# Second mixing stage of a decoder layer: the second tile of exponentials turned between denominators and numerators, layer-norm normalisations one slot later

## The chip, the cores and the metric

The kernel runs on one core of one Trainium2 chip. Five engines work beside one another, each with its own instruction stream: TensorE (PE in the profile; its weight loads are PEld), VectorE (DVE), ScalarE (ACT), GpSimd (POOL) and SyncE (SP), which only issues DMAs in this stage. The metric is the device time of one execution in microseconds, the median of several runs. A difference of about 0.2% (7 us) is what the measurement can tell from none.

## The reference, cut to what matters

A decoder layer on x of shape (4, 1024, 512) in float32: self-attention, a cross "attention-free" mixing with its own feed-forward net, and a quantised feed-forward net. The change touches only the second half of the mixing:

```python
ek = jnp.exp(k - max_k)
ew = jnp.exp(w - max_w)                      # w is zero where |t - j| >= 128
num = jnp.einsum('tj,bjd->btd', ew, ek * v)
den = jnp.einsum('tj,bjd->btd', ew, ek)
y = jax.nn.sigmoid(q) * num / den
attn = y @ wo + bo
a = _layer_norm(attn + emb, gamma, beta)
```

## The kernel before, in words

The layer is a chain of stages with a barrier between them; `mix_out` (L1399 to L1834) is the one the change touches. It computes `a` above from exponentials that the stage before left in DRAM, transposed (`ek_cols`, `ekv_cols`).

**Tiling.** There are four batches, the *blocks* b = 0..3, and each has 1024 tokens, eight tiles of 128. A *slot* is one pass of the loop `for s in range(TB)` in the function `body` that each engine has; block and slot together walk over 32 token tiles. Since w is zero away from the diagonal, tile s needs only the exponentials of the tiles s-1, s and s+1, and a rank-one remainder that is one more product with summed tiles. Every product is made of float32r high and low parts (hi·hi, lo·hi, hi·lo), so a full slot has 1 + 9 products of 512 columns for the denominators, as many for the numerators, and 12 for the product with `wo`; the first and last slot of a block (s = 0 and 7) have only 1 + 6 each for denominators and numerators. Blocks run through `sequences` (L1477): block 0 and block 3 are unrolled, 1 and 2 are one hardware loop.

**TensorE's order in a slot** (`body`, L1688). `turn_y` (L1637): y of tile s-2 transposed into PSUM. `turn_e(*ahead, 0)` (L1619): first kind of exponentials (ek) of tile s+2 transposed. `weigh` "den" and `weigh` "num" (L1652, L1658). `turn_e(*ahead, 1)`: second kind (ek·v) of tile s+2. In the last slot of a block `turn_sums` (L1628). `out_product` of tile s-2 (L1681). Both kinds of exponentials pass through the same PSUM bank `turned[:, 1]`, so `turn_e` waits until ScalarE has read the one before. Denominators, numerators and out products take four PSUM banks in turn (`free_bank`): the denominators of slot s+1 take the bank of the out product of slot s-1, and start when VectorE has read it, in its `residual` of slot s. The out product waits for the low part of its turned y (`y_lo_ready`).

**ScalarE** rounds the turned y (`round_y`, L1728) and copies and rounds the turned exponentials (`round_e`, L1715 and L1716). Before its first slot is over it also rounds `wo`.

**VectorE's order in a slot** (`body`, L1815). `split_y` of tile s-2 (L1762), which releases the out product; `divide` of tile s (L1770, L1773 the reciprocal, L1776 the product that gives y); in the last slot of a block `split_sums` (L1758); `residual` of tile s-3 (L1788 adds `emb` to the out product and frees its bank, L1790 takes statistics). When four tiles, a *half*, are there, `residual` also aggregates the statistics (L1795), computes an inverse root in 14 small instructions (L114 to L119), and **normalises the four tiles** of the half (L1802). For the first half (h = 0) of a block this falls in slot 6, for the second (h = 1) in slot 2 of the next block. The very last half takes `finish_last` (L1808, L1812) in its place.

**GpSimd's order in a slot**: `split_e` for both kinds of exponentials of tile s+2 (L1567, their low part, `e_lo_ready`, for which the denominators of the next slot wait), and then, in some slots, `scale_and_shift` of normalised tiles (L1575 and L1577, two instructions of 512 columns for a tile; with the fourth tile of a half the half is stored, L1581) or `widen_sums` (L1560). Where it scales which tiles is written out by hand: half 0 in slots 7 and 0, half 1 in slots 3 and 4, two tiles each.

**SyncE** loads exponentials four tiles ahead (`load_block`, after both kinds of the tile before were turned), and `expq` and `emb` rows (`load_rows`, L1519 and L1521, after denominators and out products four slots back were read).

## Time and profile before

| | |
|---|---|
| median of 3 runs | 3494.24 us (3490.68 to 3495.98) |
| profiled execution | 3493.09 us |
| span of its trace | 3491.2 us |
| mean granted TensorE clock | 0.964 of full |
| TensorE busy (whole kernel) | 3155.4 us, 90% of the span |
| VectorE / ScalarE / GpSimd busy | 2342.3 / 1767.5 / 1170.5 us |
| `mix_out`: first turn of exponentials to last store issued | 1921.33 to 2267.68 us |

A timeline row reads: start in us from the start of the span, duration in us, engine, source line, operation, tile written <- tiles read, partitions x elements, and xN where N instructions that follow one another are merged. In square brackets stands how long the engine was idle just before the row, and whose end released it. A matmul's duration is longer than the time until the next one starts, since matmuls overlap; the pace is the distance of starts. For TensorE, 512 columns at the full granted clock of 2.4 GHz start 0.23 us apart in this stage, and at 1.2 GHz 0.43 us apart.

### The profile page before, as it was taken

How to read it: one execution, taken by the hardware profiler on the slowest of the kernel's cores; microseconds unless marked ns; L12 is line 12 of the kernel's file. 1: busy time of each engine (PE TensorE's matmuls, PEld its weight loads, DVE VectorE, ACT ScalarE, POOL GpSimd, SP SyncE). 2: the span in 40 equal slices, each digit the busy share in tenths (PEclk: the TensorE clock that was granted, in tenths of full speed). 3: DMA queues.
4: the chain of work that ended last, by engine and by line, in shares of the span. 5: the costliest groups of instructions: out<-in, count | busy, mean ns of one | idle time of the engine just before them, and what ended most of it. 6: DMA issues, size and time to landing. Idle time of an engine off the chain costs nothing. (4 is left out here: it accounts for less than half of the span.)

```text
span 3491.2 us, 57104 instructions
## 1 busy us (share of the span) xinstructions
PE 3155.4 (90%) x19208; PEld 2283.6 (65%) x19234; DVE 2342.3 (67%) x4197; ACT 1767.5 (51%) x3130; POOL 1170.5 (34%) x901
## 2 busy tenths in 40 slices
PE   6998899999999999879997899779999999768887
PEld 5777566666666666557775677568888888534443
DVE  5562788888888888645553688835544444589996
ACT  3331788888888888722222322132222222176662
POOL 2343411221122113144432355411111110068886
PEclk9999999999999999989999899989999999899999
DMA  6764321222122112266543644241111110301111
GB/s 216 245 240 165 97 63 57 78 74 61 57 84 69 61 57 87 70 212 220 203 177 125 177 127 135 81 152 40 43 42 42 43 43 31 109 23 33 61 49 67
DMA packets 239351, 350.53 MB, mean 100 GB/s; under 512 B 31792, under 2 KB 129104, under 8 KB 239184
## 3 DMA queue, kind: packets, MB, share of 16 engines
q1 hardware_dynamic: 208256, 290.41, 26.0%
q0 software_dynamic: 8912, 32.82, 2.8%
q10 hardware_dynamic: 22016, 25.17, 2.0%
q8 instruction: 93, 1.52, 0.2%
q14 instruction: 74, 0.61, 0.1%
HBM read 210.68 MB, written 137.64 MB: 100 GB/s over the span
## 5 line engine op out<-in xcount | busy, mean ns | idle before, releaser
L887 DVE CUSTOM_DVE_ANT_0 attend_scores<-attend_scores,attend_bias_table 128x1024 f32<-128x1024 f32 x512 | 630.5, 1232 | 165.5 <-PE attend_scores L741 154.8
L814 ACT ACTIVATE attend_probs<-attend_scores,attend_neg_max 128x1024 f32<-128x1024 f32 x512 | 571.3, 1116 | 141.8 <-DVE attend_neg_max L887 132.0
L753 PE MATMUL attend_turned<-ident,attend_probs 128*128 128x128 f32 x4096 | 556.9, 275 | 12.4 <-DVE attend_probsT L895 12.3
L753 PEld LDWEIGHTS attend_turned<-ident,attend_probs 128*128 128x128 f32 x4096 | 472.5, 140 | 121.1 <-DVE attend_probsT L895 31.2
L741 PE MATMUL attend_scores<-attend_k_stack,attend_q_stack 96*128 96x512 f32 x1024 | 372.9, 446 | 19.1 <-DMA attend_q_stack<-qk_parts 16.0
L822 ACT COPY attend_probsT<-attend_turned 128x512 f32<-128x512 f32 x640 | 359.1, 583 | 24.6 <-PE attend_turned L753 23.0
L2209 DVE TENSOR_TENSOR cross_ffn_h_lo<-cross_ffn_hidden,cross_ffn_h_hi 128x512 fp32r<-128x512 f32 x128 | 95.9, 754 | 351.2 <-ACT cross_ffn_h_hi L2107 350.6
L703 POOL TENSOR_TENSOR attend_out_parts<-attend_out_full,attend_out_parts 128x256 fp32r<-128x256 f32 x64 | 46.5, 727 | 847.6 <-ACT attend_out_parts L829 847.6
L768 PE MATMUL attend_out_acc<-attend_probsT,attend_v_in 128*32 128x256 f32 x4096 | 312.9, 389 | 0.7 <-DVE attend_out_full L905 0.7
L741 PEld LDWEIGHTS attend_scores<-attend_k_stack,attend_q_stack 96*128 96x128 f32 x1024 | 153.9, 189 | 176.4 <-issue 154.7
L895 DVE COPY attend_probsT<-attend_turned 128x512 f32<-128x512 f32 x384 | 263.6, 686 | 1.0 <-PE attend_turned L753 1.0
L2104 ACT ACTIVATE cross_ffn_hidden<-cross_ffn_h_acc,cross_ffn_b_cols 128x512 f32<-128x512 f32 x128 | 88.2, 689 | 261.6 <-PE cross_ffn_h_acc L2021 242.7
L697 POOL TENSOR_TENSOR attend_bias_table<-attend_neg_distance,attend_slope_now 128x1920 f32<-128x1920 f32 x64 | 214.8, 3387 | 1.4 <-POOL attend_slope_now L689 0.2
L2380 POOL TENSOR_TENSOR quantised_ffn_conv<-quantised_ffn_conv,quantised_ffn_right_tap 128x512 f32<-128x512 f32 x128 | 177.9, 1390 | 98.0 <-DVE quantised_ffn_conv L2551 98.0
L2032 PE MATMUL cross_ffn_out_acc<-cross_ffn_w_hi,cross_ffn_h_hi 128*128 128x512 f32 x512 | 203.8, 398 | 4.4 <-DVE cross_ffn_h_lo L2209 4.4
L2019 PE MATMUL cross_ffn_h_acc<-cross_ffn_aT_hi,cross_ffn_w_hi 128*128 128x512 f32 x512 | 200.6, 392 | 5.2 <-issue 5.2
L2107 ACT CAST cross_ffn_h_hi<-cross_ffn_hidden 128x512 fp32r<-128x512 f32 x128 | 79.6, 622 | 238.8 <-PE cross_ffn_out_acc L2034 237.8
L2020 PE MATMUL cross_ffn_h_acc<-cross_ffn_aT_hi,cross_ffn_w_lo 128*128 128x512 f32 x512 | 200.2, 391 | 0.0
L2021 PE MATMUL cross_ffn_h_acc<-cross_ffn_aT_lo,cross_ffn_w_hi 128*128 128x512 f32 x512 | 200.1, 391 | 0.0
L2033 PE MATMUL cross_ffn_out_acc<-cross_ffn_w_lo,cross_ffn_h_hi 128*128 128x512 f32 x512 | 199.6, 390 | 0.0
L2034 PE MATMUL cross_ffn_out_acc<-cross_ffn_w_hi,cross_ffn_h_lo 128*128 128x512 f32 x512 | 199.6, 390 | 0.0
L2386 POOL TENSOR_TENSOR quantised_ffn_h_scaled<-quantised_ffn_h,quantised_ffn_scale_row 128x512 f32<-128x512 f32 x128 | 163.0, 1276 | 12.9 <-ACT quantised_ffn_scale_row L2522 8.2
(294 smaller groups left out, 6648.6 us busy)
## 6 DMA issues: line engine op xcount, KB each, us to landing
qk_parts<-qkv_qk_out SPq DMA_DIRECT2D x64, 512.0 KB, 3.2
attend_k_stack<-qk_parts SPq DMA_DIRECT2D x192, 128.0 KB, 2.5
attend_q_stack<-qk_parts SPq DMA_DIRECT2D x192, 128.0 KB, 2.7
qkv_wq_raw<-L_ffn_w POOLq DMA_DIRECT2D x16, 1024.0 KB, 7.8
o_parts<-attend_out_parts ACTq DMA_DIRECT2D x64, 256.0 KB, 2.5
carried_o_in<-o_parts SPq DMA_DIRECT2D x32, 512.0 KB, 6.1
qkv_x_in<-x SPq DMA_DIRECT2D x8, 1024.0 KB, 6.0
v_rows<-qkv_v_out SPq DMA_DIRECT2D x32, 256.0 KB, 3.4
```

The source lines that it names most:

```text
L697: pool.tensor_tensor(bias_table[:, h], neg_distance[:, :], slope_now[:, h:h + 1].to_broadcast([P, SPAN]), ALU.mult).then_inc(table_ready, 1)
L741: last = pe.matmul(scores[:, i % 2, k * HALF:(k + 1) * HALF], q_stack[:, h, queries], k_stack[:, h, k * HALF:(k + 1) * HALF], start=True, ...
L753: last = pe.transpose(turned[:, x, c], probs[:, i % 2, k * P:(k + 1) * P], ident[:, :])
L768: last = pe.matmul(out_acc[rows, 0:QG], v_in[:, c, rows], probsT[:, (qg - 1) % 2, c, h], start=(c == 0), stop=(c == TB - 1))
L814: act.activation(probs[:, i % 2], scores[:, i % 2], ACT.Exp, bias=neg_max[:, i % 4:i % 4 + 1], scale=-1.0, accum_out=den[:, qg % 2, j, h:h ...
L822: act.copy(probsT[:, qg % 2, x * HB:(x + 1) * HB, h, j * P:(j + 1) * P], turned[:, x]).then_inc(copied[x], 1)
L887: dve.tensor_tensor_reduce(scores[:, i % 2], scores[:, i % 2], bias_table[:, h, at:at + T], -1.0, BIG, ALU.add, ALU.min, neg_max[:, i % 4: ...
L895: dve.tensor_copy(probsT[:, qg % 2, HB:TB, h, j * P:(j + 1) * P], turned[:, 1]).then_inc(copied[1], 1)
L2019: pe.matmul(out, w1_hi[:, c, cols], aT_hi[:, c], start=c == 0, stop=False)
L2020: pe.matmul(out, w1_lo[:, c, cols], aT_hi[:, c], start=False, stop=False)
L2021: last = pe.matmul(out, w1_hi[:, c, cols], aT_lo[:, c], start=False, stop=c == KB - 1)
L2032: pe.matmul(out_acc[:, t], hi, w2_hi[:, j], start=j == 0, stop=False)
```

## The change

Three things. TensorE turns the second kind of exponentials after the denominators and not after the numerators. VectorE's normalisations leave `residual` and become `normalise(h)`, called one slot later, after `divide` and ahead of `split_sums` and `residual`: half 0 in slot 7, half 1 in slot 3 of the next block. GpSimd scales and shifts half 0 in slots 0 and 1 of the next block, half 1 in slots 4 and 5, and widens the sums in slot 6 in place of 5; for the last block all four tiles of half 0 come after the slots.

```diff
@@ GpSimd, body
-                        if s == 0 and not first:
-                            scale_and_shift(b - 1, 0, range(2, HT))
-                        if s in (3, 4) and not first:
-                            scale_and_shift(b - 1, 1, range(2 * (s - 3), 2 * (s - 2)))
-                        if s == 5 and more:
+                        if s in (0, 1) and not first:
+                            scale_and_shift(b - 1, 0, range(2 * s, 2 * s + 2))
+                        if s in (4, 5) and not first:
+                            scale_and_shift(b - 1, 1, range(2 * (s - 4), 2 * (s - 3)))
+                        if s == 6 and more:
                             widen_sums(b + 1)
-                        if s == 7:
-                            scale_and_shift(b, 0, range(2))
@@ GpSimd, after the slots
-                scale_and_shift(B - 1, 0, range(2, HT))
+                scale_and_shift(B - 1, 0, range(HT))
@@ TensorE, body
-                        for kind in ("den", "num"):
-                            weigh(b, s, kind)
+                        weigh(b, s, "den")
                         if ahead:
                             turn_e(*ahead, 1)
+                        weigh(b, s, "num")
                         if more and s == TB - 1:
                             turn_sums(b + 1)
@@ VectorE
                         if isinstance(i, int) and i == N // P - 1:
                             finish_last(h)
-                        else:
-                            for j in range(HT):
-                                dve.tensor_scalar(z[:, h, j], z[:, h, j], moments[:, j, 0:1], rstd[:, j:j + 1],
-                                                  ALU.subtract, ALU.mult).then_inc(norm_ready, 1)
+
+                def normalise(h):
+
+                    for j in range(HT):
+                        dve.tensor_scalar(z[:, h, j], z[:, h, j], moments[:, j, 0:1], rstd[:, j:j + 1],
+                                          ALU.subtract, ALU.mult).then_inc(norm_ready, 1)
@@ VectorE, body
                         divide(b, s)
+                        if s == HT + LAG + 1:
+                            normalise(0)
+                        if s == LAG + 1 and not first:
+                            normalise(1)
                         if more and s == TB - 1:
                             split_sums(b + 1)
```

## Rows read from the trace of the kernel before

**Rows 1.** Waits of the stage, 1925 to 2270: engine line <- releaser: us, times, longest.
```profile
PE mix_out_acc L1681 <- DVE mix_out_yT_lo L1762: 25.0, 9, 4.9
PE mix_out_acc L1652 <- DVE mix_out_z L1788: 6.1, 5, 1.5
```
**Rows 2.** Timeline, PE: block 2, slot 3, and the start of slot 4.
```profile
2115.91 0.60 PE L1637 MATMUL mix_out_turned<-ident,mix_out_y 128*128 128x128 f32 x4
...
2119.11 0.40 PE L1652 MATMUL mix_out_acc<-mix_out_sums,mix_out_e_stack 96*128 96x512 f32 x1
...
2121.43 0.60 PE L1619 MATMUL mix_out_turned<-ident,mix_out_cols_in 128*128 128x128 f32 x4
2123.66 0.50 PE L1681 MATMUL mix_out_acc<-mix_out_w_hi,mix_out_yT_hi 128*128 128x512 f32 x1 [1.63 <-DVE mix_out_yT_lo L1762]
...
2126.56 0.60 PE L1637 MATMUL mix_out_turned<-ident,mix_out_y 128*128 128x128 f32 x4
...
2128.97 0.50 PE L1652 MATMUL mix_out_acc<-mix_out_sums,mix_out_e_stack 96*128 96x512 f32 x1 [1.37 <-DVE mix_out_z L1788]
```
**Rows 3.** Timeline, DVE: the same second half (block 2, slots 2 and 3).
```profile
2118.44 1.22 DVE L118 TENSOR_TENSOR mix_out_nt_square<-mix_out_nt_square,mix_out_nt_half 128x4 f32<-128x4 f32 x1
2119.69 0.16 DVE L119 SCALAR_TENSOR_TENSOR mix_out_rstd<-mix_out_nt_square,mix_out_rstd 128x4 f32<-128x4 f32 x1
...
2121.09 1.91 DVE L1802 TENSOR_SCALAR mix_out_z<-mix_out_z,mix_out_moments,mix_out_rstd 128x512 f32<-128x512 f32 x4
2122.92 0.68 DVE L1762 TENSOR_TENSOR mix_out_yT_lo<-mix_out_turned,mix_out_yT_hi 128x512 fp32r<-128x512 f32 x1
...
2128.23 0.68 DVE L1788 TENSOR_TENSOR mix_out_z<-mix_out_acc,mix_out_emb_in 128x512 f32<-128x512 f32 x1
```
**Rows 4.** Timeline, POOL and ACT: the same slot, both splits and the rounding before.
```profile
2118.34 1.29 POOL L1567 TENSOR_TENSOR mix_out_e_lo<-mix_out_e_full,mix_out_e_hi 128x512 fp32r<-128x512 f32 x1 [2.52 <-ACT mix_out_e_hi L1716]
2123.28 1.28 POOL L1567 TENSOR_TENSOR mix_out_e_lo<-mix_out_e_full,mix_out_e_hi 128x512 fp32r<-128x512 f32 x1 [3.65 <-ACT mix_out_e_hi L1716]
...
2117.61 0.59 ACT L1716 CAST mix_out_e_hi<-mix_out_turned 128x512 fp32r<-128x512 f32 x1
```
**Rows 5.** Timeline, DVE and PE: a first half (block 1, slot 7, block 2, slot 0).
```profile
2080.35 3.85 DVE L1802 TENSOR_SCALAR mix_out_z<-mix_out_z,mix_out_moments,mix_out_rstd 128x512 f32<-128x512 f32 x4
...
2084.85 0.50 PE L1681 MATMUL mix_out_acc<-mix_out_w_hi,mix_out_yT_hi 128*128 128x512 f32 x1 [3.98 <-DVE mix_out_yT_lo L1762]
...
2089.30 0.60 PE L1637 MATMUL mix_out_turned<-ident,mix_out_y 128*128 128x128 f32 x4
...
2091.79 0.47 PE L1652 MATMUL mix_out_acc<-mix_out_sums,mix_out_e_stack 96*128 96x512 f32 x1 [1.46 <-DVE mix_out_z L1788]
```
**Rows 6.** Timeline, PE: out products after waits of 1.86 and 4.12 us.
```profile
2044.46 0.50 PE L1681 MATMUL mix_out_acc<-mix_out_w_hi,mix_out_yT_hi 128*128 128x512 f32 x1 [1.86 <-DVE mix_out_yT_lo L1762]
...
2048.91 0.60 PE L1637 MATMUL mix_out_turned<-ident,mix_out_y 128*128 128x128 f32 x4
...
2005.40 0.79 PE L1681 MATMUL mix_out_acc<-mix_out_w_hi,mix_out_yT_hi 128*128 128x512 f32 x1 [4.12 <-DVE mix_out_yT_lo L1762]
...
2010.69 0.61 PE L1637 MATMUL mix_out_turned<-ident,mix_out_y 128*128 128x128 f32 x4
```
**Rows 7.** Timeline, PE, POOL and DVE: block 0, slots 1 and 2.
```profile
1951.12 0.47 PE L1652 MATMUL mix_out_acc<-mix_out_sums,mix_out_e_stack 96*128 96x512 f32 x1 [2.33 <-POOL mix_out_e_lo L1567]
...
1957.76 0.47 PE L1681 MATMUL mix_out_acc<-mix_out_w_hi,mix_out_yT_hi 128*128 128x512 f32 x1
...
1947.86 4.35 POOL L1567 TENSOR_TENSOR mix_out_e_lo<-mix_out_e_full,mix_out_e_hi 128x512 fp32r<-128x512 f32 x2 [6.03 <-ACT mix_out_e_hi L1716]
...
1954.47 0.68 DVE L1762 TENSOR_TENSOR mix_out_yT_lo<-mix_out_turned,mix_out_yT_hi 128x512 fp32r<-128x512 f32 x1
```
**Rows 8.** Timeline, PE and DVE: the last first half, block 3, slot 7 and after.
```profile
2242.13 0.80 PE L1681 MATMUL mix_out_acc<-mix_out_w_hi,mix_out_yT_hi 128*128 128x512 f32 x1 [4.93 <-DVE mix_out_yT_lo L1762]
...
2248.12 0.69 DVE L1762 TENSOR_TENSOR mix_out_yT_lo<-mix_out_turned,mix_out_yT_hi 128x512 fp32r<-128x512 f32 x1
```

## The prediction, as made before the result was known

> **What bounds the kernel now.** The page gives TensorE 90% of the span and the granted clock 0.964; the change touches one stage of some 346 us, so I read that stage. The first view is its waits [rows 1]. TensorE is held by VectorE: 25.0 us before the out product, for the low part of the turned y, and 6.1 us before the denominators, for the read that frees the bank. The timeline says where. In slot 3 of block 2 [rows 2] the slot starts at 2115.91, its numerators at 2119.11, the turn of the second kind at 2121.43; then TensorE waits 1.63 us, the out product takes 2.90 us (2123.66 to 2126.56), and it waits again 1.37 us for the bank. An unhindered slot is 3.20 + 2.32 + 0.36 + 2.90 = 8.8 us. VectorE's side [rows 3] shows why: the inverse root ends and the normalisation begins at 2121.09, then come the split of y (2122.92), the division, and at 2128.23 the read that frees the bank. Those follow one another without a gap, so **VectorE's chain decides when slot 4's denominators start**, at 2128.97, wherever TensorE lost its time before. There are seven such half ends: three second halves, three first halves inside [rows 5], and one first half at the stage's end [rows 8]. In the inner first half the chain takes 2091.79 - 2080.35 = 11.4 us.
>
> **The change, part by part.**
>
> *The normalisation moved.* It goes from ahead of split and division to behind them, but stays ahead of the read of the out product. Its four instructions have left the place where the out product waits for them and stay in front of the read for which the denominators wait. The number of VectorE instructions between the inverse root and that read is the same, and none was idle there, so the chain is no shorter: gain 0 at the denominators. What does change is where TensorE idles. In the second half the split now starts at 2121.09, the out product 0.74 us later, at about 2121.9, which is when TensorE comes to it; the slot ends near 2124.9, the next denominators could start near 2125.7, and wait until 2128.97 or later. **Two waits of 1.63 and 1.37 us become one of over 3 us**; the inner first half's 3.98 and 1.46 us become about 1.4 and some 6.
>
> *The clock.* At 1.63 us of waiting the out product ran at 2.4 GHz (2.90 us) [rows 2]. After 1.86 us it took 2048.91 - 2044.46 = 4.45, after 3.98 us 2089.30 - 2084.85 = 4.45, after 4.12 us 5.29 us [rows 5, 6]: part or all of its products started 0.43 us apart, the 1.2 GHz level. These falls lose 1.55, 1.55 and 2.39 us, a mean of 1.8. Before, they cost nothing: they lay inside the time in which VectorE's chain had to finish anyway. After, the long wait stands right before denominators and numerators, on which VectorE's next division and all that follows hang, and TensorE is the bound again from there (VectorE idles in an ordinary slot). So each is paid. 7 waits x 1.8 = **+12.6 us**; ends 7 x 0 (the clock stays up) and 7 x 2.4 = 16.8. I take the mean, since the new waits are as long as these or longer (the one at the end of the stage has 4.93 us already [rows 8]).
>
> *GpSimd beside VectorE.* One step of the inverse root took 1.22 us where its neighbour took 0.16 [rows 3]; it started at 2118.44, inside GpSimd's split of 2118.34 to 2119.63 [rows 4], and ended with it. Four normalisations took 1.91 us where GpSimd was idle, and 3.85 us where it split and scaled [rows 3, 5]. So an instruction of VectorE on on-chip operands that meets one of GpSimd's loses about 1.0 us. The earlier turn brings the second split 2.32 us forward, from 2123.28 to 2120.96 [rows 4]: it now meets the last steps of the inverse root, which end at 2121.09. In an inner first half the denominators are 0.7 us shorter, so the split comes earlier still: met, +1.0. In second halves it is a matter of 0.1 us: 0 or 1.0, I take 0.6. The moved normalisation starts, in the second half, at 2128.23 - 1.83 = 2126.4, and the next slot's first split 2.43 us after that slot's start (as 2118.34 - 2115.91), at 2127.3: met once, +1.0 where it was 0. In the inner first half it is met once and no more by the scaling, which now comes later: 2 meetings become 1, -1.0, against the +1.0. Second halves 3 x (1.0 + 0.6) = **+4.8 us** (ends 0 and 6.0); inner first halves 0 (ends -3 and +3). At the last first half there are no splits: the waits for the out product go from 4.93 to about 1.2, the normalisation of four tiles beside the scaling costs the same in its new place, and the next split of y stays at 2248.12 [rows 8]: 0, beyond its clock term.
>
> *The turn between denominators and numerators.* Same instructions, same changes between transposes and products: 0 for itself. It needs the first kind rounded: ScalarE ends that at 2117.61 + 0.59 = 2118.20, and the denominators end at 2119.11 [rows 4, 2]: 0.9 us in hand, 0.2 in the short slots of a block. If late there, up to 0.3 x 7 = +2.1. Numerators come 0.4 us later, under the reciprocal, hidden; the loads that wait for both turns are issued 2.3 us sooner, into queues that have time. **One place gains**: in block 0 the second split of slot 1 got caught in the split of `wo` and held the denominators of slot 2 for 2.33 us [rows 7]. Turned before the numerators, it is done by then. The slot then goes on until the out product, which needs the split of y at 1954.47, plus 0.74 = 1955.2 instead of 1957.76: **-2.5 us** (ends 0 and -2.6).
>
> *GpSimd's pairs and the widening.* Work 0. A pair of tiles is four instructions of 1.3 us behind two splits of 1.3: 7.8 of 8.8 us, so a slot's splits may start late but end before the next slot's denominators. Half 0 is stored about a slot before VectorE writes its buffer again in slot 3, half 1 about a slot before slot 7; if that cover went, VectorE would wait inside the chain and each us would count. Widening in slot 6 is still ahead of the turn of the sums in slot 7. The four tiles at the end (10.4 us from about 2244) are stored before the last store's issue at 2267.7.
>
> **The sum.** 12.6 + 4.8 + 0 - 2.5 = +14.9 us. The profiled execution took 3493.1 us, 1.15 under the median 3494.24 and inside its spread: 3508.0.
>
> **A page's rule beside it.** The clock in these rows fell only after waits of 1.86 us and more, and held after the 1.37 us wait that had two groups of transposes (0.8 us) in front of it [rows 2]. The Trainium skill (TensorE: Matmul & The Clock Gate, Part 4: PE-mode transpose) says that transposes do not count as TensorE activity in the same way. By that, the shorter waits of the first halves, about 1.4 us before the out product behind a turn of exponentials and of sums, could cost a fall as well. By that rule the trace disagrees at 1.37 + 0.8.
>
> **Rivals.**
> A. *The clock does not charge for the merged wait*, staying up or recovering before work that counts. For: at 1.63 it held. Against: three of three longer ones fell. Sum without 12.6: +2.3, 3495.4. Chance 0.19.
> B. *The normalisation fills idle time* (faster). Place: between division and read in slots 3 and 7. In an ordinary slot VectorE idles about 1.9 us; if the inverse root ended that much earlier in the slot, the 1.85 us of normalisation would fall out of the chain at six half ends, waits would stay under 1.8 us and the clock up: -11.1 - 2.5 = -13.6, 3479.5. It decides once VectorE has over 1.8 us idle between the inverse root and the read; against it, [rows 3] leave no gap. Chance 0.13.
> C. *Shorter waits cost a fall too*, the mechanism that the rule above describes: four first halves more, 4 x 1.8 = +7.2, 3515.2. Chance 0.08.
> D. *The earlier turn stalls TensorE* and the split is not earlier: the gain of 2.5 goes and 2.1 is added: +19.5 with the rest, 3512.6. Chance 0.05.
>
> **How the numbers follow.** The forecast has 0.55, C and D stand with it on the slower side: 0.68. About 0.2% (7 us) is what a measurement of this kernel tells from no change. A lies within it, and so would a forecast whose falls are nearly all short, which the forecast's share hardly reaches; B holds nearly all of faster. Faster 0.14, same 0.19, slower 0.67. The forecast's own terms go from +2 to +21; the range runs from 3489 (between A and B, with the spread of runs below A) to 3516.
>
> **What the changed profile would show.** Right: waits before L1681 down from 25.0 to some 10 us, waits before L1652 on L1788 up from 6.1 to 25 or more, six of them 3.5 us or longer; products of L1658 at 0.43 us apart after them; four normalisations of 2.8 us in slots 3 and 7; no wait of 2.33 us at 1951. Wrong: denominators of slots 4 and 0 starting sooner after the slot before than now (B), or the same with products 0.23 us apart (A).

## The result, and the profile after

The changed kernel takes 3509.85 us (median of 6 runs, 3505.41 to 3512.21) where the kernel before takes 3495.11 (6 runs beside it, 3490.68 to 3496.28): 1.0041 times as long, 95% interval 1.0030 to 1.0053, or 14.7 us slower. Its profiled execution took 3509.41 us, 16.3 more than that of before, and the stage `mix_out`, from the first turn of exponentials to the last store issued, went from 346.35 to 363.28 us (1923.12 to 2286.40), +16.9. The whole difference of the two profiled executions lies in the stage. In what follows a stage length is always between these two points of a profiled execution.

The busy line of the page of the changed kernel:

```profile
PE 3158.7 (90%) x19234; PEld 2289.1 (65%) x19234; DVE 2348.7 (67%) x4197; ACT 1767.4 (50%) x3130; POOL 1167.6 (33%) x901
```

The page of before has the same busy times within 7 us, so a share of busy time shows nothing here. The waits do. In the changed kernel the lines are two lower than before (L1650 for L1652, L1679 for L1681, L1760 for L1762, L1786 for L1788). Waits of the stage, the same view as [rows 1]:

```profile
PE mix_out_acc L1650 <- DVE mix_out_z L1786: 29.5, 6, 5.8
...
PE mix_out_acc L1679 <- DVE mix_out_yT_lo L1760: 16.9, 9, 6.8
```

The wait of the denominators for the read of the out product went from 6.1 to 29.5 us, in six waits. The wait for the split of y went from 25.0 to 16.9; 6.8 of that is one wait at the end of the stage. The timeline of TensorE, block 2, slots 3 and 4, answers to [rows 2]:

```profile
2123.76 0.60 PE L1635 MATMUL mix_out_turned<-ident,mix_out_y 128*128 128x128 f32 x4
...
2129.73 0.43 PE L1679 MATMUL mix_out_acc<-mix_out_w_hi,mix_out_yT_hi 128*128 128x512 f32 x1
...
2132.57 0.60 PE L1635 MATMUL mix_out_turned<-ident,mix_out_y 128*128 128x128 f32 x4
...
2137.74 0.79 PE L1650 MATMUL mix_out_acc<-mix_out_sums,mix_out_e_stack 96*128 96x512 f32 x1 [4.14 <-DVE mix_out_z L1786]
2138.33 0.63 PE L1656 MATMUL mix_out_acc<-mix_out_e_hi,mix_out_ewT_hi 128*128 128x512 f32 x1
2138.76 0.63 PE L1656 MATMUL mix_out_acc<-mix_out_e_hi,mix_out_ewT_lo 128*128 128x512 f32 x1
```

Slot 3 is unhindered now (2132.57 - 2123.76 = 8.81 us), the out product comes with no wait, and slot 4 begins with 4.14 us of waiting. Then products start 0.43 us apart, the 1.2 GHz level, up to the turn at 2142.17; the slot lasts 15.63 us (to 2148.20). VectorE in the same stretch, answering to [rows 3]:

```profile
2126.29 1.22 DVE L118 TENSOR_TENSOR mix_out_nt_square<-mix_out_nt_square,mix_out_nt_half 128x4 f32<-128x4 f32 x1
...
2128.92 0.69 DVE L1760 TENSOR_TENSOR mix_out_yT_lo<-mix_out_turned,mix_out_yT_hi 128x512 fp32r<-128x512 f32 x1
...
2134.24 2.85 DVE L1802 TENSOR_SCALAR mix_out_z<-mix_out_z,mix_out_moments,mix_out_rstd 128x512 f32<-128x512 f32 x4
2137.01 0.68 DVE L1786 TENSOR_TENSOR mix_out_z<-mix_out_acc,mix_out_emb_in 128x512 f32<-128x512 f32 x1
...
2142.41 0.69 DVE L1768 SCALAR_TENSOR_TENSOR mix_out_recip<-mix_out_expq_in,mix_out_acc 128x512 f32<-128x512 f32 x1 [3.41 <-PE mix_out_acc L1656]
```

Nothing idles between the inverse root and the read at 2137.01. The four normalisations take 2.85 us instead of 1.91, and behind the slow denominators it is VectorE that waits, 3.41 us at 2142.41. Here VectorE waits for products at the slower clock: the fall is paid. GpSimd, which stretches the normalisation:

```profile
2128.82 1.29 POOL L1567 TENSOR_TENSOR mix_out_e_lo<-mix_out_e_full,mix_out_e_hi 128x512 fp32r<-128x512 f32 x1 [1.33 <-ACT mix_out_e_hi L1714]
2135.00 1.34 POOL L1567 TENSOR_TENSOR mix_out_e_lo<-mix_out_e_full,mix_out_e_hi 128x512 fp32r<-128x512 f32 x1 [4.90 <-ACT mix_out_e_hi L1714]
```

The split of 2135.00 lies inside the normalisation of 2134.24 to 2137.09. The second split, at 2128.82, comes earlier as foreseen and just touches the end of the inverse root; in blocks 1 and 3 it met one more of the root's steps. In a first half (block 0 to block 1) TensorE shows the other pattern, answering to [rows 5, 6]:

```profile
2002.97 0.50 PE L1679 MATMUL mix_out_acc<-mix_out_w_hi,mix_out_yT_hi 128*128 128x512 f32 x1 [1.41 <-DVE mix_out_yT_lo L1760]
...
2005.87 0.60 PE L1635 MATMUL mix_out_turned<-ident,mix_out_y 128*128 128x128 f32 x4
...
2012.67 0.76 PE L1650 MATMUL mix_out_acc<-mix_out_sums,mix_out_e_stack 96*128 96x512 f32 x1 [5.77 <-DVE mix_out_z L1786]
...
2021.15 0.60 PE L1635 MATMUL mix_out_turned<-ident,mix_out_y 128*128 128x128 f32 x4
```

The out product after 1.41 us of waiting ran at the full clock (2005.87 - 2002.97 = 2.90 us); the denominators after 5.77 us did not, and the slot took 15.28 us. An unhindered slot 0 is 7.38 us by estimate: 8.77 us, the length of most full slots, less six products of 0.23. One with a wait and no fall is some 0.2 longer than the two together (in e9 below 9.69 = 7.38 + 2.08 + 0.23), so 13.36 would have done at the full clock: 1.9 us are the clock's.

### The profile page after: what moved, and what is told of

Same layout as the page of the kernel before. It is cut to its first block and busy times, and to the rows that moved or that the text cites. A ratio compares the mean times of both kernels' runs of the same rounds, so it can differ in the third digit from the quotient of the medians.

```text
span 3507.5 us, 57137 instructions
## 1 busy us (share of the span) xinstructions
PE 3158.7 (90%) x19234; PEld 2289.1 (65%) x19234; DVE 2348.7 (67%) x4197; ACT 1767.4 (50%) x3130; POOL 1167.6 (33%) x901
```

## The experiments

"Before" and "after" below mean the two kernels; ratios are against the kernel before, run on the same chip. The "idle products" of two kernels write to a PSUM bank that holds nothing then and nobody reads; they add work and leave the outputs as they are.

### e1: the turn alone

Before, with the order of TensorE alone changed: denominators, turn of the second kind, numerators.

```diff
-                        for kind in ("den", "num"):
-                            weigh(b, s, kind)
+                        weigh(b, s, "den")
                         if ahead:
                             turn_e(*ahead, 1)
+                        weigh(b, s, "num")
```

> The kernel before with the first part alone: the second kind of exponentials turned between denominators and numerators; normalisations and scaling where they were. Theory (chain and clock): the start of block 0 gains 2.5 us; GpSimd's second split now meets the inverse root, so the two chains to the freed bank grow by 1.0 us in three first halves and by 0.6 us on average in three second halves; the longer waits before the out products bring falls of the clock, which lie inside VectorE's chain and cost nothing. Sum -2.5 + 3.0 + 1.8 = +2.3 us against before, about 3497. Inverse roots of 5.2 us from aggregation to the next instruction in place of 4.2. Rival (the turn is the whole gain and meetings of GpSimd and VectorE cost nothing): -2.5 us, about 3492.5.

Measured: 3504.79 us (3501.24 to 3511.26), ratio 1.0027 [1.0016, 1.0037]; stage 356.75, +10.4. A miss. VectorE in the second half of block 1 shows the reason:

```profile
2039.90 1.22 DVE L118 TENSOR_TENSOR mix_out_nt_square<-mix_out_nt_square,mix_out_nt_half 128x4 f32<-128x4 f32 x1
...
2042.59 1.16 DVE L119 SCALAR_TENSOR_TENSOR mix_out_rstd<-mix_out_nt_square,mix_out_rstd 128x4 f32<-128x4 f32 x1
2043.78 3.81 DVE L1802 TENSOR_SCALAR mix_out_z<-mix_out_z,mix_out_moments,mix_out_rstd 128x512 f32<-128x512 f32 x4
```

and GpSimd beside it:

```profile
2042.44 1.28 POOL L1567 TENSOR_TENSOR mix_out_e_lo<-mix_out_e_full,mix_out_e_hi 128x512 fp32r<-128x512 f32 x1 [1.34 <-ACT mix_out_e_hi L1716]
2044.41 1.50 POOL L1575 TENSOR_TENSOR mix_out_z<-mix_out_z,mix_out_gamma_row 128x512 f32<-128x512 f32 x1 [0.68 <-DVE mix_out_z L1802]
2045.98 1.32 POOL L1577 TENSOR_TENSOR mix_out_z<-mix_out_z,mix_out_beta_row 128x512 f32<-128x512 f32 x1
```

The second split is over before the normalisation, so GpSimd takes the first normalised tile at once and scales it while VectorE is normalising the others: 3.8 us instead of 1.9. The inverse root is met twice (1.22 and 1.16). Block 3 shows the same; in block 2 the second split began inside the last step of the root and ran beside the normalisation too, which took 4.70 us, and the root was met once. Three second halves at about (1.0 + 1.9) and three first halves at 1.0, less the 2.5 us at the start, make 3 x 2.9 + 3.0 - 2.5 = +9.2 of the 10.4; the start gave 2.1 here, and the rest of the difference is not explained. The later scaling of the whole change is thus no mere tidying: it takes GpSimd out of the way of the earlier turn (e5).

### e2: everything but the turn

After, with TensorE's order put back.

```diff
-                        weigh(b, s, "den")
+                        for kind in ("den", "num"):
+                            weigh(b, s, kind)
                         if ahead:
                             turn_e(*ahead, 1)
-                        weigh(b, s, "num")
```

> The changed kernel with the turn put back behind the numerators: normalisations one slot later and ahead of the read, GpSimd in pairs. Theory (chain and clock): nothing gained at the start; second halves pay one meeting of the moved normalisation (1.0) and the clock (1.9), first halves save one meeting (1.0) and pay the clock (2.2), the end pays the clock (1.8): 3 x 2.9 + 3 x 1.2 + 1.8 = +14.1 us against before, about 3509; six waits of 3 us or more before the denominators. Rival (it is the turn between denominators and numerators that costs): near 0, about 3495.

Measured: 3508.33 us (3502.04 to 3509.22), ratio 1.0035 [1.0023, 1.0048]; stage 358.36, +12.0. The six waits before the denominators are those of after (5.78, 4.14, 5.76, 4.14, 5.58, 4.13 us) and the six normalisations before them take 2.85 us: the moved normalisation, with the later scaling and without the turn, brings the merged wait, the fall of the clock and its meeting with a split. The wait at the start is there again (2.32 us, 2.33 in [rows 7]), so it is the turn that removes it. The profiled execution was the fastest of the five, 3502.04 us.

### e3: the normalisation one place further, behind the read

After, with the calls of `normalise` moved behind `residual`.

```diff
                         divide(b, s)
-                        if s == HT + LAG + 1:
-                            normalise(0)
-                        if s == LAG + 1 and not first:
-                            normalise(1)
...
                             residual(b, s - LAG - 1)
+                        if s == HT + LAG + 1:
+                            normalise(0)
+                        if s == LAG + 1 and not first:
+                            normalise(1)
```

> The changed kernel with the four normalisations called behind the residual and not ahead of it, all else the same. Theory (the freed bank decides, and the clock follows the long wait): VectorE reads the out product 2.85 us sooner at six half ends, the denominators start that much sooner, of which about 1 us is given back in the slot after, where the division comes late; the waits fall to 1 to 3 us and most falls of the clock with them (2.0 each). 6 x 3.9 = 23 us less than the changed kernel: about 3487, 8 us less than before. The last first half is unchanged. Rival (VectorE's total work in the two slots decides, wherever the normalisation stands): no difference from the changed kernel, about 3510.

Measured: 3486.38 us (3482.97 to 3488.98), ratio 0.9974 [0.9963, 0.9985]; stage 338.81, -7.5. This is the experiment that isolates the place: the whole change is in it, and only the order of the four normalisations and what followed them, the read above all, is another. TensorE's first denominators of blocks 1 and 2:

```profile
2011.59 0.47 PE L1650 MATMUL mix_out_acc<-mix_out_sums,mix_out_e_stack 96*128 96x512 f32 x1 [3.00 <-DVE mix_out_z L1786]
...
2089.18 0.47 PE L1650 MATMUL mix_out_acc<-mix_out_sums,mix_out_e_stack 96*128 96x512 f32 x1 [3.00 <-DVE mix_out_z L1786]
```

The waits fell by about the length of the normalisation, from 5.77 to 3.00 and from 4.14 to 1.37 us. Behind two of the three first halves 0.66 and 0.81 us come back as a wait one slot later; the rest lies in VectorE's idle time. The clock fell after one of the six waits where it had fallen after all six. That is Rival B's mechanism, with the normalisation in another place.

### e4: after, with TensorE busy in the wait

Fourteen idle products before the denominators of slot 4, twenty-two before the next-to-last out product.

```diff
+                def idle_products(n):
+                    for _ in range(n):
+                        pe.matmul(sum_acc[:, 0], w_hi[:, 0, 0:P], w_hi[:, 0], start=True, stop=True)
...
+                        if s == HT and not first:
+                            idle_products(14)
                         weigh(b, s, "den")
...
+                    if s == TB:
+                        idle_products(22)
                     out_product(B - 1, s)
```

> The changed kernel with products added that nobody reads (into the bank of the turned sums, free at that time): 14 ahead of the denominators of slot 4 in blocks 1 to 3, 22 ahead of the out product of the last block's tile 6. At 0.23 us apart they take 3.3 and 5.1 us of waits of 4.1 and 6.8 us and do no other work. Theory (the fall of the clock after the long wait is charged in full): the work after those four waits runs at 2.4 GHz and gives back 1.6, 2.5, 1.6 and 1.8 us, 7.5 us less than the changed kernel, about 3502; the three first halves are untouched. Rival (the clock's fall is covered by VectorE, and the time comes from the chain alone): no difference, about 3510.

Measured: 3504.88 us (3499.25 to 3513.32), ratio 1.0029 [1.0020, 1.0037]; stage 355.98. Against after that is -5.0 us in the medians, where about -7.5 was expected, and the two intervals overlap, so the times alone do not settle it; the slots do. TensorE in block 1:

```profile
2046.85 3.46 PE L1640 MATMUL mix_out_sum_acc<-mix_out_w_hi 128*128 128x512 f32 x14
2051.26 0.50 PE L1654 MATMUL mix_out_acc<-mix_out_sums,mix_out_e_stack 96*128 96x512 f32 x1 [0.95 <-DVE mix_out_z L1794]
```

The three slots 4 last 13.21, 13.21 and 13.22 us instead of 14.72, 15.63 and 14.74: -1.5, -2.4 and -1.5. The denominators begin when VectorE lets them, as before, but at the full clock. So 3.5 us of useless products in the wait make the slot shorter, and 5.4 us of the loss in these three slots is the clock. The missing part is at the end of the stage: there 1.88 us of waiting stayed behind the idle products (2256.42), and eight products of the out product started 0.39 to 0.43 us apart all the same. The profiled stage is 7.3 us shorter than after's and so looks better than it is: in slots 0, which this kernel leaves alone, its falls happened to be 1.3 us shorter in sum, and 0.6 us lie before the first turn of y.

### e5: the change without the moved normalisation

```diff
-                def normalise(h):
-
-                    for j in range(HT):
...
+                        else:
+                            for j in range(HT):
+                                dve.tensor_scalar(z[:, h, j], z[:, h, j], moments[:, j, 0:1], rstd[:, j:j + 1],
+                                                  ALU.subtract, ALU.mult).then_inc(norm_ready, 1)
```

> The change without the moved normalisations: the turn between denominators and numerators, and GpSimd's scaling a slot later in pairs, but the normalisations in their old place, right behind the inverse root. The run with the turn alone came to +9.7 us where +2.3 was expected; its normalisations of second halves took 3.8 us, since GpSimd, with its second split already done, went on to scale beside them. Theory: it is the scaling beside the normalisation that cost 1.9 us in each second half, and the same in first halves; with the scaling a slot later they take 1.9 us. Against before: start -2.5, first halves 3 x (1.0 - 1.9), second halves 3 x 0.6 (the inverse root met twice in two of three), end 0: -3.4 us, about 3492. Rival (the turn itself costs, through the splits that meet the inverse root or in another way): as with the turn alone, about 3504.

Measured: 3491.80 us (3488.63 to 3497.43), ratio 0.9994 [0.9985, 1.0004]; stage 344.9, -1.5. Turn and later scaling together cost nothing: no difference that can be told from none. With the normalisations moved as well the stage is 18 us longer than this one. The slowdown is the moved normalisation's.

### e6: after, with no split beside the normalisation

GpSimd's first split of slots 4 and 0 waits until the four tiles are normalised.

```diff
                         ahead = block_ahead(b, s, more)
+                        if s in (0, HT) and not first:
+                            pool.wait_ge(norm_ready, ((b - 1) * 2 + (1 if s else 0) + 1) * HT)
```

> The changed kernel, with one wait more on GpSimd: in slots 4 and 0 it starts the first split of exponentials only when the half's four normalisations are done. Theory (GpSimd's split beside the moved normalisation holds VectorE for 1.0 us, and that lies in the chain to the freed bank): the six inner normalisations take 1.9 in place of 2.85 us and the denominators after them start 0.95 us sooner: -5.7 us against the changed kernel, about 3504. Rival (the 2.85 us is VectorE's own, or GpSimd's late split costs as much elsewhere): no difference, about 3510.

Measured: 3502.70 us (3498.20 to 3505.35), ratio 1.0019 [1.0010, 1.0028]; stage 356.0, -7.3 against after, where -5.7 was expected. VectorE in block 1:

```profile
2046.83 1.91 DVE L1804 TENSOR_SCALAR mix_out_z<-mix_out_z,mix_out_moments,mix_out_rstd 128x512 f32<-128x512 f32 x4
```

With GpSimd held, the normalisations take 1.91 us and the waits before the denominators are 0.95 us shorter each (4.83 and 3.19 us): 6 x 0.95 = 5.7. The rest is about what the clock took in one slot: it stayed up after one of the three waits of slots 4 (3.19 us, block 1; the slot lasted 12.23 us, the other two 13.68 and 13.79).

### e7: before, with TensorE busy in its waits

The counterpart of e4: six idle products ahead of the out product of slot 3, eighteen in slot 7 of the last block, in the kernel before.

```diff
+                        if s == HT - 1 and not first:
+                            idle_products(6)
+                        if s == TB - 1 and not more:
+                            idle_products(18)
                         if not (first and s < LAG):
```

> The kernel before with products that nobody reads ahead of the out product: 6 in slot 3 of blocks 1 to 3 (waits of 1.6 to 1.9 us), 18 in slot 7 of block 3 (wait of 4.9 us). Theory (before the change the clock's falls in these slots lay inside VectorE's chain and cost nothing): the out products after them run at 2.4 GHz, the denominators of slot 4 start no sooner, time within 1 us of before, 3495. Rival (a fall costs the same wherever it is): 1.6 + 1.8 us less, about 3491.6.

Measured: 3494.48 us (3491.83 to 3500.77), ratio 0.9999 [0.9989, 1.0009]; stage 347.73, +1.4. TensorE in block 2, against [rows 2]:

```profile
2126.26 0.50 PE L1685 MATMUL mix_out_acc<-mix_out_w_hi,mix_out_yT_hi 128*128 128x512 f32 x1 [0.24 <-DVE mix_out_yT_lo L1770]
...
2131.57 0.50 PE L1656 MATMUL mix_out_acc<-mix_out_sums,mix_out_e_stack 96*128 96x512 f32 x1 [1.37 <-DVE mix_out_z L1796]
```

In block 1, where the clock had fallen after 1.86 us [rows 6], slot 3 is now 10.88 us long instead of 12.43, and slot 4 is 10.40 instead of 8.84, by its wait for the read: 1.55 us gained and 1.56 given back. Here a fall of the clock costs nothing, since VectorE's chain is the longer one. This shows the prediction's distinction from the side of before, as e4 does from the side of after, but on one fall: in blocks 2 and 3 the clock had not fallen in slot 3 (waits of 1.63 and 1.72 us). At the end of the last block the idle products took the fall away too (the slot lasted 12.05 us instead of 13.83), but the next out product still came only with its split of y, now after 3.12 us of waiting instead of 1.40, and the clock fell there: that slot took 8.10 us instead of 4.90, and the stage is 1.4 us longer.

### e8: inverse root and normalisation spread over slots

After, with the root's last six steps moved into slots 3 and 7, between the split of y and the division, and the normalisation to the same place in slots 4 and 0.

```diff
-                        rsqrt(dve, moments[:, :, 1], rstd[:, :], nt_half[:, :], nt_square[:, :], stat_step, s0 + 2 * HT)
...
+                            inverse_root(b, h, 0, HALF_STEPS)
...
+                        if s == TB - 1:
+                            inverse_root(b, 0, HALF_STEPS, RSQRT_STEPS)
+                        if s == HT - 1 and not first:
+                            inverse_root(b - 1, 1, HALF_STEPS, RSQRT_STEPS)
+                        if s == 0 and not first:
+                            normalise(0)
+                        if s == HT and not first:
+                            normalise(1)
                         divide(b, s)
-                        if s == HT + LAG + 1:
-                            normalise(0)
-                        if s == LAG + 1 and not first:
-                            normalise(1)
...
```

> A version that the readings point to: the changed kernel's turn and GpSimd pairs, and each half's VectorE work spread over three slots, at the place where VectorE otherwise waits for denominators (behind the split of y, ahead of the division): 8 of the 14 steps of the inverse root stay in slot 2 or 6, 6 come in slot 3 or 7, the normalisations in slot 4 or 0; at the end the last first half is normalised behind the read. Theory: VectorE's idle 1.9 us of a full slot takes a third of the work each, second halves cost nothing any more (3.6 us each before), first halves still fall in the two short slots, where about 3 of 7.5 us remain; with the start's 2.5 us and a few at the end: some 27 us less than before, about 3468. Rival (the steps between split and division delay the division, since VectorE is late there anyway): near the run with the normalisation behind the read, 3486.

Measured: 3494.06 us (3489.01 to 3497.08), ratio 0.9991 [0.9982, 1.0000]; stage 342.5, -3.8. A miss by 26 us. VectorE in block 1, slot 3:

```profile
2043.35 0.69 DVE L1760 TENSOR_TENSOR mix_out_yT_lo<-mix_out_turned,mix_out_yT_hi 128x512 fp32r<-128x512 f32 x1
...
2044.61 1.14 DVE L1812 SCALAR_TENSOR_TENSOR mix_out_rstd<-mix_out_nt_square,mix_out_rstd 128x4 f32<-128x4 f32 x1 [0.30 <-DVE mix_out_nt_square L1811]
...
2046.47 0.69 DVE L1768 SCALAR_TENSOR_TENSOR mix_out_recip<-mix_out_expq_in,mix_out_acc 128x512 f32<-128x512 f32 x1
...
2051.19 0.68 DVE L1786 TENSOR_TENSOR mix_out_z<-mix_out_acc,mix_out_emb_in 128x512 f32<-128x512 f32 x1
```

Every piece still stood in front of a read. From one read to the next VectorE had no gap beyond the 0.30 us shown in which a piece could go, so the spreading moved the work and hid little of it: waits of 2.53 to 4.56 us before the denominators remained, and the clock fell after all six. An ordinary slot has idle time between split and division, and the expectation counted on it; in these slots the root's first steps had made the split late, and it was gone.

### e9: the same pieces behind the reads

Six root steps behind the read with which the half is complete, eight behind the next slot's read, the normalisation behind the one after; the root's steps have a semaphore of their own. The edit against e8:

```diff
+                        divide(b, s)
+                        if more and s == TB - 1:
+                            split_sums(b + 1)
+                        if not (first and s <= LAG):
+                            residual(b, s - LAG - 1)
                         if s == TB - 1:
                             inverse_root(b, 0, HALF_STEPS, RSQRT_STEPS)
...
                             normalise(1)
-                        divide(b, s)
-                        if more and s == TB - 1:
-                            split_sums(b + 1)
-                        if not (first and s <= LAG):
-                            residual(b, s - LAG - 1)
...
```

> The spread version with each piece behind the read of the out product of its slot and not ahead of the division: 6 steps of the inverse root right behind the aggregation (slot 2 or 6), 8 behind the read of slot 3 or 7, the four normalisations behind the read of slot 4 or 0; the inverse root counts its steps on a semaphore of its own. The version before this one came to 3494 us where 3468 was expected: its pieces between split and division all stood ahead of the read that frees the bank, so the time between two reads of VectorE was as long as ever. Theory (what counts is the work between two reads: 8.8 us of TensorE against 6.8 of VectorE in a full slot, next to nothing over in the short slots 7 and 0): second halves lose under 1 us each in place of 3.6, first halves 4 in place of 7.5, the start gains 2.5: some 20 us less than before, about 3475. Rival (any piece of these delays something else by its length, wherever it stands): no better than the run with the normalisation behind the read, 3486.

Measured: 3475.96 us (3473.36 to 3479.23), ratio 0.9947 [0.9934, 0.9961], 19 us faster than before; the stage runs from 1921.53 to 2250.50, 329.0 us, -17.4. VectorE in block 1, slots 3 and 4:

```profile
2041.07 0.69 DVE L1789 BATCH_NORM_STATS2 mix_out_stats<-mix_out_z 128x6 f32<-128x512 f32 x1
2041.68 0.15 DVE L1812 TENSOR_TENSOR mix_out_nt_square<-mix_out_nt_square,mix_out_nt_half 128x4 f32<-128x4 f32 x1
...
2044.41 0.69 DVE L1769 SCALAR_TENSOR_TENSOR mix_out_recip<-mix_out_expq_in,mix_out_acc 128x512 f32<-128x512 f32 x1 [0.48 <-PE mix_out_acc L1657]
...
2049.13 0.68 DVE L1787 TENSOR_TENSOR mix_out_z<-mix_out_acc,mix_out_emb_in 128x512 f32<-128x512 f32 x1
...
2050.45 3.85 DVE L1821 TENSOR_SCALAR mix_out_z<-mix_out_z,mix_out_moments,mix_out_rstd 128x512 f32<-128x512 f32 x4
```

and the waits of its stage:

```profile
PE mix_out_acc L1651 <- DVE mix_out_z L1787: 14.5, 12, 2.1
```

The eight root steps and the split of y are over 0.48 us before the division can begin. The waits for the read are many and short, 2.1 us at most, and from block 1 up to the end of the last block the clock stayed up after each. The normalisation met GpSimd and took 3.85 us, but behind the read that cost less than 2.85 us did in front of it. This version beats both kernels.

## Why the prediction was right

3508.0 was forecast and 3509.85 measured, inside the range of 3489 to 3516. The forecast's mechanism held; its rule for VectorE beside GpSimd was worded too widely (below, in the last section). That +14.9 us stands so near the 14.7 between the medians is in part luck: the terms were off by up to 1.4 us, in both directions, and the stage of the profiled executions grew by 16.9. The sizes, against the profile:

- **The chain is no shorter, the waits merge.** Forecast: 25.0 us down to some 10, 6.1 up to 25 or more, six waits of 3.5 us or longer. Measured: 16.9 (10.1 without the end of the stage) and 29.5, in six waits of 4.13 to 5.77 us. e3 shows the cause by its opposite: the read moved ahead of the normalisation takes 2.77 us out of each wait before the denominators.
- **The clock.** Taken: 1.8 us for each of seven falls. What the six slots lasted beyond their unhindered length, their wait and the 0.2 us that go with one: 1.92, 2.14 and 2.51 us in slots 0, 1.57, 2.48 and 1.59 in slots 4, a mean of 2.0 and a sum of 12.2, for a forecast of 6 x 1.8 = 10.8. From the start of the last block's slot 6 to the last store the stage is 1.2 us longer, which holds the seventh. That a fall had cost nothing before (e7, one fall) and is paid after (e4, three falls) is shown by adding work in both places; in slots 0 and at the end no run took the fall away, and there the price is read from the lengths of slots.
- **GpSimd beside VectorE.** Taken: 1.0 + 0.6 in second halves, 0 in first. The normalisations went from 1.91 to 2.85 us (second) and from 3.85 to 2.85 (first); from its aggregation to the next split the inverse root took 5.49, 4.24 and 5.26 us in the second halves, where it took 4.25 to 4.49 before. The 0.6 stood for "met or not", and two of three were met. First halves, as taken: the root 1.0 longer, the normalisation 1.0 shorter. Together that is 3 x 0.94 + 2.0 = 4.8, as forecast. e6 takes the meeting with the normalisation away and the stage loses 7.3 us, 5.7 of them by this.
- **The start.** Taken: -2.5. The wait of 2.33 us [rows 7] is gone, and the first out product of the stage comes 34.84 us after the first turn instead of 36.43: -1.6. The first `expq` load was issued 14.76 us after the first turn instead of 13.81. Counted from that load the first out product comes 20.08 us later instead of 22.62, which is the forecast's 2.5; in the seven other kernels with the earlier turn the same distance is 20.03 to 20.09, while the load itself comes at 13.86 to 14.66. So the turn gave what was forecast, and the load took 0.9 us back; why its time varies from profile to profile stays open.
- **The sum.** 12.2 + about 5 - 1.6 + 1.2 = 16.8 of the 16.9 us of the stage. Against the stage the forecast's 14.9 was short by the clock of the inner slots (1.4) and by the smaller gain at the start (0.9), and over by 0.6 at the end. No wait of VectorE for a store shows in the changed profile, so the cover that the pairs left was enough.

**The rivals.** A (the clock does not charge) is refuted by e4, where 5.4 us came back in three slots. B (the normalisation fills idle time) did not occur where the change put it, because no gap lies between root and read; it is true one place further on (e3, e9), and I had described that condition without seeing how near it was. C (shorter waits cost a fall) did not occur: the out products after 1.01 to 1.41 us of waiting took 2.90 us, though in the inner slots 7 the eight transposes of the sums (1.04 us) stood right in front of the wait. From 1960 us on, in none of the eleven kernels' profiles does a product start 0.43 us behind another in the out product or the denominators after a wait of 1.2 to 1.81 us. The Trainium skill (TensorE: Matmul & The Clock Gate, Part 4: PE-mode transpose) has the rule that transposes do not count as activity in the same way; these rows give it no support, but they do not refute it either, for there is one case the other way: near the start of the stage in e7 the clock fell after a wait of 1.24 us that had twelve transposes and a wait of 0.60 us among them in front (products from 1953.68 us). D (the earlier turn stalls TensorE) did not occur: in slot 3 of block 2 the products follow one another, 8.81 us for the slot.

**What the runs corrected.** The forecast costed the turn and GpSimd's pairs apart, at 0 and at 0 "for itself". The sum holds only for both together: e1 shows the turn alone at +10.4 us of the stage, and e5, with the pairs, at -1.5. A part costed at nothing was the cover of another part. I had named the meeting with the split but not the scaling that then begins earlier.

## What to carry to other kernels

When an engine's chain sets the pace through the buffers that it frees, moving work within that chain is worth nothing until it passes the instruction that frees the buffer; ask of each position "in front of which read?", and then move past it (e3: four instructions past one read, some -23 us against after for the same work; against before the whole edit gives -8.7). Where idle time is unavoidable, look at which stretch the slower clock afterwards falls on: on work that has slack it was free (e7), in front of the bound it was paid (e4). And two edits that each look like nothing can be each other's cover: cost them together and alone.

## What was not expected of the hardware

How long TensorE had waited did not settle whether its clock fell. Over the eleven profiles of this case, from 1960 us to the end of the stage: after waits of 1.21 to 1.81 us before products of 512 columns it never did, after 3.23 us and more it always did. Between, both occur: it fell after 1.86, 1.88, 2.51, 2.53, 2.64, 2.73, 2.83, 3.03, 3.04 and 3.12 us, and held after 2.08 (e9), 2.81 (e3) and 2.84 us (e5). Waits of 3.00 us in the same place of the same kernel (e3) did both, and of three waits of 3.18 and 3.19 us in e6 one was followed by no fall. Before 1960 us, where the stage starts and waits follow one another closely, shorter ones were enough: in e7 the clock fell after 1.24 and 1.75 us, while in after it held after 2.16 us (1946.34). In e3 the fall came late. TensorE's timeline, block 1, slot 0:

```profile
2011.89 0.40 PE L1656 MATMUL mix_out_acc<-mix_out_e_hi,mix_out_ewT_hi 128*128 128x512 f32 x1
2012.13 0.40 PE L1656 MATMUL mix_out_acc<-mix_out_e_hi,mix_out_ewT_lo 128*128 128x512 f32 x1
...
2012.83 0.53 PE L1656 MATMUL mix_out_acc<-mix_out_e_hi,mix_out_ewT_lo 128*128 128x512 f32 x1
2013.16 0.63 PE L1656 MATMUL mix_out_acc<-mix_out_e_lo,mix_out_ewT_hi 128*128 128x512 f32 x1
```

The first products behind the wait start 0.23 to 0.24 us apart. The one at 2012.83 lasts longer, and the next, at 2013.16, is the first with the duration of the lower level, 1.6 us after the wait ended at 2011.59; the slot still lost 12.19 - 7.38 - 3.00 - 0.2 = 1.6 us. What separates these cases is not settled.

The meetings of VectorE and GpSimd were steadier than expected. In the rows above a step on four columns that met a GpSimd instruction took 1.14 to 1.22 us instead of 0.16, and four normalisations mostly took 1.91, 2.85 or 3.8 us (2.29 to 2.38 in the second halves of e3, once 4.70 in e1). GpSimd paid little: 1.29 us became 1.34 beside the normalisation (2135.00), and 1.50 in the worst row above (e1).

Not every instruction of VectorE pays, though, and here the forecast's rule (on-chip operands, about 1.0 us for a meeting) was too wide. The reciprocal also reads and writes on-chip memory. In before, from 1960 us on, 28 of 29 of them ran beside a GpSimd instruction, and each took 3.35 us, as the other did. One of them, in block 2, slot 3, began inside the second split of [rows 4] (2123.28 to 2124.56):

```profile
2124.24 3.35 DVE L1773 RECIPROCAL mix_out_recip<-mix_out_recip 128x512 f32<-128x512 f32 x1
```

The forecast used its rule only for the root's steps and the normalisations, and those do pay, so the sum is untouched.
